# Splitting the two expert scatters of an item into steps of their own, with newly ordered ends and zero rows written region by region

### What does this kernel compute?

```python
# x: (32, 112, 256), ctx: (32, 375, 256), 16 heads of 16
x = x + tanh(g_xattn) * cross_attention(layernorm(x), ctx)
s = layernorm(x)
y = ln1(s + self_attention(s))                 # 32 items of 112 rows
gates = softmax(y @ gW + gb)                   # 8 experts
top2_scores, top2_idx = top_k(gates, 2)
w = (one_hot(top2_idx, 8) * top2_scores[..., None]).sum(1)
h = relu(einsum("nd,edf->enf", y, W1) + b1)    # 256 -> 512
ff = einsum("ne,end->nd", w, einsum("enf,efd->end", h, W2) + b2)
x = x + tanh(g_ffn) * ln2(y + ff)
```

### Which lines change?

`E.send` becomes `E.send0` and `E.send1`, one indirect DMA each. `E.send0` waits for the row itself, `E.send1` for its copy, and both for the row numbers. In `ORDER` the two stand side by side where `E.send` stood. `FIRST` and `LAST` are written anew in whole; in `LAST` the two sends of an item may stand apart. The zero rows of `sent`, written by 8 DMAs at the load of item 5, are written by one DMA at each of the loads of items 14 to 21.

```diff
--- before.py
+++ after.py
@@ -179,59 +179,60 @@
 PROBS = 4
 
 ORDER = [
-    "A.k0", "N.load+2", "N.ctx+2", "E.send-4", "M.max1-1", "F.aT-1", "A.k1", "M.max2-1", "E.copy-3", "E.aT-2",
-    "F.out-1", "B.s1-1", "F.shift-1", "E.oN-1", "F.load+3", "E.out-2", "C.qk0-1", "C.qk1-1", "F.norm-1", "M.max3-1",
-    "B.pv0-1", "B.pv1-1", "B.s2-1", "E.norm-2", "M.mT-1", "A.v0", "E.gate-2", "M.max0", "A.xT+1", "A.v1", "X.max",
-    "B.pv2-1", "D.pv-1", "E.pick-2", "F.res+1", "B.s0", "E.rank-2", "X.mT", "A.q+1", "C.bias-1", "C.v-1", "D.s",
-    "N.ln+1", "F.oN", "C.yT"]
+    "A.k0", "N.load+2", "N.ctx+2", "E.send0-4", "E.send1-4", "M.max1-1", "F.aT-1", "A.k1", "M.max2-1", "E.copy-3",
+    "E.aT-2", "F.out-1", "B.s1-1", "F.shift-1", "E.oN-1", "F.load+3", "E.out-2", "C.qk0-1", "C.qk1-1", "F.norm-1",
+    "M.max3-1", "B.pv0-1", "B.pv1-1", "B.s2-1", "E.norm-2", "M.mT-1", "A.v0", "E.gate-2", "M.max0", "A.xT+1", "A.v1",
+    "X.max", "B.pv2-1", "D.pv-1", "E.pick-2", "F.res+1", "B.s0", "E.rank-2", "X.mT", "A.q+1", "C.bias-1", "C.v-1",
+    "D.s", "N.ln+1", "F.oN", "C.yT"]
 
 FIRST = """
-    A.k0 N.ctx S.set S.mask A.k1 N.ln N.ln A.xT L.K A.k0 N.load A.q A.v0 A.xT N.load M.max0 L.Q A.q M.max1 A.k1 N.ctx
-    M.max2 L.V N.ln L.R A.v1 A.v0 L.B M.max3 A.v1 A.xT M.max0 M.mT A.k0 M.max1 W.gate0 B.s0 L.C0 A.v0 B.s1 L.C1 W.fold
-    M.max2 A.k1 M.max3 A.q B.s2 L.C2 M.mT L.C3 W.gate1 A.v1 B.s0 B.pv0 N.ln B.pv1 B.pv2 N.load N.load M.max0 A.xT A.k0
...
+    N.load N.ln A.xT S.set N.ctx A.k0 S.mask N.ln N.ln A.q A.k1 L.K A.xT A.k0 M.max0 A.k1 M.max1 A.xT L.B L.Q A.q
+    M.max2 A.v0 M.max3 A.q N.ln A.v1 N.ctx M.max0 M.mT A.v0 M.max1 F.res A.k0 N.load L.R M.max2 A.k1 B.s0 A.xT W.fold
+    A.v1 M.max3 W.gate0 N.load B.s1 M.mT A.v0 B.s2 B.pv0 W.gate1 M.max0 B.pv1 B.pv2 N.load M.max1 A.k0 B.s0 F.oN L.V
+    L.C0 L.C1 L.C2 L.C3 A.k1 N.ctx F.load N.ctx M.max2 F.aT A.q M.max3 F.out W.gate2 B.s1 B.pv0 M.mT A.v1 B.s2 C.yT
+    A.v0 F.norm F.load F.shift M.max0 A.k0 M.max1 B.pv1 B.pv2 N.ln B.s0 F.oN C.qk0 C.qk1 M.max2 A.xT A.v1 M.max3 F.aT
...
 LAST = """
-    C.bias N.ctx E.copy A.k0 M.max1 F.aT A.k1 B.s1 E.send E.aT A.v0 M.max2 B.pv0 B.pv1 M.max3 E.oN E.out B.s2 M.mT
-    F.out E.send C.qk0 M.max0 B.pv2 D.pv B.s0 F.oN A.k0 A.k1 E.norm M.max1 F.aT E.copy F.norm C.v B.s1 A.xT N.load
...
-    E.gate E.aT B.s2 E.pick F.norm F.res C.bias E.copy E.rank C.v E.out C.yT X.max E.norm F.load B.pv0 B.pv1 B.pv2 D.s
-    F.oN X.mT C.qk0 F.aT E.gate D.pv D.s E.send F.shift E.pick E.rank C.qk1 E.oN F.out X.max D.pv E.aT F.norm C.v E.oN
-    E.copy E.out C.yT X.mT E.norm C.qk0 C.qk1 C.bias E.copy E.gate E.aT E.send D.s E.pick C.v E.rank E.out X.max D.pv
-    E.oN X.mT E.send C.bias E.norm E.aT D.s E.gate E.out F.shift E.copy E.pick E.norm D.pv E.oN E.rank E.aT E.gate
-    E.pick E.send E.copy E.copy E.out E.rank E.norm E.gate E.send E.send E.pick E.rank""".split()
+    E.aT N.ctx B.pv0 M.max1 E.oN E.copy E.out B.s1 E.send0 E.send1 E.send0 E.send1 E.norm F.aT N.load N.load A.k0 A.k1
+    C.qk0 E.gate F.out B.s2 F.norm A.v0 M.max2 A.v1 F.shift C.bias M.max3 D.pv A.xT M.max0 M.mT E.aT C.qk1 M.max1
...
+    F.shift B.pv1 X.mT X.max C.yT E.rank C.bias C.bias B.pv2 D.s X.mT F.oN F.res E.norm C.qk0 C.qk1 E.gate E.pick D.pv
+    F.aT D.s E.rank E.oN F.out X.max F.norm D.pv E.send0 E.send1 E.aT E.oN E.out E.copy E.aT X.mT E.send0 C.v C.yT
+    C.qk0 E.norm E.gate E.out E.pick D.s E.send1 E.rank C.qk1 E.norm E.send0 E.send1 C.v F.shift D.pv X.max F.shift
+    E.copy E.oN X.mT E.gate E.aT C.bias E.pick D.s E.rank E.out E.norm D.pv E.oN E.copy E.gate E.send0 E.send1 E.send0
+    E.aT E.pick E.rank E.out E.copy E.copy E.norm E.gate E.pick E.send1 E.send0 E.send1 E.rank""".split()
 
 BEGIN, END = 10, 24
 
@@ -591,12 +592,12 @@
                 n = t.item("N")
                 if t.only != "N.load":
                     return
-                if n == 5:
-
+                if 14 <= n < 14 + E:
+
+                    e = n - 14
                     sp.wait_ge(rows_zeroed, 5)
-                    for e in range(E):
-                        sp.dma_start(io["sent"][e * REGION:e * REGION + P, :].rearrange("p (h d) -> p h d", h=2),
-                                     zero_row[:, :].unsqueeze(1).to_broadcast([P, 2, SENT // 2])).then_inc(margins_zeroed, DMA)
+                    sp.dma_start(io["sent"][e * REGION:e * REGION + P, :].rearrange("p (h d) -> p h d", h=2),
+                                 zero_row[:, :].unsqueeze(1).to_broadcast([P, 2, SENT // 2])).then_inc(margins_zeroed, DMA)
                 if n == 6:
                     sp.wait_ge(taken["W.gate"], 3)
                 if 6 <= n < 6 + E // 2:
@@ -711,15 +712,17 @@
                             pool.wait_ge(taken["E.out"], t.item("C", 1, -2))
                         pool.tensor_tensor(y_bias[:, t.slot("C", 3), :], y[:, k, :], bso[0:T, :],
                                            ALU.add).then_inc(y_biased, 1)
-                    elif step == "E.send":
-
-                        n, k = t.item("E"), t.slot("E")
-                        pool.wait_ge(xm_copied, t.item("E", 1, 1))
+                    elif kind_of(step) == "E.send":
+
+                        n, k, i = t.item("E"), t.slot("E"), index_of(step)
+                        if i == 0:
+                            pool.wait_ge(gained, t.item("E", 2, 2))
+                        else:
+                            pool.wait_ge(xm_copied, t.item("E", 1, 1))
                         pool.wait_ge(row_steps, t.item("E", 6, 6))
                         settled(pool, passed_pool)
-                        for i in range(TOP):
-                            pool.indirect_dma_start(out=io["sent"], out_offset=bass.IndirectOffsetOnAxis(
-                                ap=send_row[:, k, i:i + 1], axis=0), in_=xm[:, k, i, :], in_offset=None).then_inc(sent[k], DMA)
+                        pool.indirect_dma_start(out=io["sent"], out_offset=bass.IndirectOffsetOnAxis(
+                            ap=send_row[:, k, i:i + 1], axis=0), in_=xm[:, k, i, :], in_offset=None).then_inc(sent[k], DMA)
                     elif step == "F.norm":
                         invert(t, "F")
```

More of the change, by code:

```diff
@@ L181 @@
 ORDER = [
[4 rows of a table removed]
-    "N.ln+1", "F.oN", "C.yT"]
-FIRST = """
-    A.k0 N.ctx S.set S.mask A.k1 N.ln N.ln A.xT L.K A.k0 N.load A.q A.v0 A.xT N.load M.max0 L.Q A.q M.max1 A.k1 N.ctx
-    M.max2 L.V N.ln L.R A.v1 A.v0 L.B M.max3 A.v1 A.xT M.max0 M.mT A.k0 M.max1 W.gate0 B.s0 L.C0 A.v0 B.s1 L.C1 W.fold
-    M.max2 A.k1 M.max3 A.q B.s2 L.C2 M.mT L.C3 W.gate1 A.v1 B.s0 B.pv0 N.ln B.pv1 B.pv2 N.load N.load M.max0 A.xT A.k0
[L192 to L204, removed]
@@ L206 @@
-LAST = """
-    C.bias N.ctx E.copy A.k0 M.max1 F.aT A.k1 B.s1 E.send E.aT A.v0 M.max2 B.pv0 B.pv1 M.max3 E.oN E.out B.s2 M.mT
-    F.out E.send C.qk0 M.max0 B.pv2 D.pv B.s0 F.oN A.k0 A.k1 E.norm M.max1 F.aT E.copy F.norm C.v B.s1 A.xT N.load
[L209 to L229, removed]
-    E.gate E.aT B.s2 E.pick F.norm F.res C.bias E.copy E.rank C.v E.out C.yT X.max E.norm F.load B.pv0 B.pv1 B.pv2 D.s
-    F.oN X.mT C.qk0 F.aT E.gate D.pv D.s E.send F.shift E.pick E.rank C.qk1 E.oN F.out X.max D.pv E.aT F.norm C.v E.oN
-    E.copy E.out C.yT X.mT E.norm C.qk0 C.qk1 C.bias E.copy E.gate E.aT E.send D.s E.pick C.v E.rank E.out X.max D.pv
-    E.oN X.mT E.send C.bias E.norm E.aT D.s E.gate E.out F.shift E.copy E.pick E.norm D.pv E.oN E.rank E.aT E.gate
-    E.pick E.send E.copy E.copy E.out E.rank E.norm E.gate E.send E.send E.pick E.rank""".split()
[4 rows of a table added]
@@ new lines @@
+    "D.s", "N.ln+1", "F.oN", "C.yT"]
+FIRST = """
+    N.load N.ln A.xT S.set N.ctx A.k0 S.mask N.ln N.ln A.q A.k1 L.K A.xT A.k0 M.max0 A.k1 M.max1 A.xT L.B L.Q A.q
[3 more added lines that the diff above has]
+    A.v0 F.norm F.load F.shift M.max0 A.k0 M.max1 B.pv1 B.pv2 N.ln B.s0 F.oN C.qk0 C.qk1 M.max2 A.xT A.v1 M.max3 F.aT
+    C.v N.ctx X.max A.k1 N.load B.s1 M.mT F.res N.ln A.q F.out F.norm B.s2 A.v0 M.max0 A.xT N.ctx A.v1 M.max1 A.k0
+    M.max2 B.pv0 B.pv1 B.pv2 N.load B.s0 F.res F.oN A.v0 M.max3 N.ctx F.load F.aT N.ln A.v1 B.s1 X.mT F.res F.out
+    F.load A.k1 B.s2 M.mT A.q B.pv0 N.load N.load F.shift F.shift B.s0 C.yT F.norm B.pv1 B.pv2 D.s F.oN C.qk0 C.qk1
+    M.max0 D.pv A.xT M.max1 F.aT C.v X.max C.yT C.bias N.ctx C.bias B.pv0 M.max2 E.oN A.q N.ln B.s1 F.load F.out A.k0
+    N.load N.load F.load B.s2 X.mT C.qk0 C.qk1 M.max3 B.pv1 B.pv2 X.max A.xT A.k1 N.ctx D.s X.mT A.v0 D.s F.norm N.ln
+    M.mT N.ctx A.q C.v F.shift F.res B.s0 F.oN F.load A.v1 C.bias F.load D.pv M.max0 C.yT F.res A.k0 N.load N.ctx
+    M.max1 F.aT A.k1 M.max2 E.aT F.out B.s1 F.shift E.oN F.load E.out C.qk0 C.qk1 F.norm M.max3 B.pv0 B.pv1 B.s2
+    E.norm M.mT A.v0 E.gate M.max0 A.xT A.v1 X.max B.pv2 D.pv E.pick F.res B.s0 E.rank X.mT A.q C.bias C.v D.s N.ln
+    F.oN C.yT A.k0 N.load N.ctx M.max1 F.aT A.k1 M.max2 E.copy E.aT F.out B.s1 F.shift E.oN F.load E.out C.qk0 C.qk1
```

(29 more changed lines are left out.)

### What does the profiler show before the change?

How to read it: one execution, slowest core, us unless ns; L and a number is a source line. 1 busy time by engine, 2 the same in 40 slices (tenths; PEclk the granted TensorE clock), 3 DMA queues, 4 the chain that set the end, 5 groups by cost and what they waited for, 6 DMA issues and landing times. The chain is left out here.

```text
span 1145.5 us, 36035 instructions
## 1 busy us (share of the span) xinstructions
PE 1099.9 (96%) x12925; PEld 833.3 (73%) x12926; DVE 820.8 (72%) x2359; ACT 701.1 (61%) x1242; POOL 267.8 (23%) x372
## 2 busy tenths in 40 slices
PE   7999999999999999999999999999939999999976
PEld 4676766777777667777677766767728999999965
DVE  6565677777777777777687678878875666666646
ACT  4676777777777777777777777776723333333313
POOL 1010212222222222222212122222431222222224
PEclk9999999999999999999999999999978999999989
DMA  5323202231111111111111101010215322222237
GB/s 172 67 61 105 73 23 86 83 106 36 37 51 36 40 40 44 36 36 36 44 45 30 45 18 57 22 48 16 75 38 171 98 69 70 73 72 66 68 137 272
DMA packets 53550, 77.35 MB, mean 68 GB/s; under 512 B 10560, under 2 KB 37568, under 8 KB 53280
## 3 DMA queue, kind: packets, MB, share of 16 engines
q1 hardware_dynamic: 43392, 52.39, 16.2%
q0 software_dynamic: 6096, 15.66, 4.1%
q10 hardware_dynamic: 3920, 7.34, 1.9%
HBM read 51.32 MB, written 24.05 MB: 66 GB/s over the span
## 5 line engine op out<-in xcount | busy, mean ns | idle before, releaser
L774 ACT ACTIVATE probs<-quad 125x1792 f32<-125x1792 f32 (+1 forms) x128 | 213.2, 1665 | 101.3 <-PE quad L1317 101.0
L1044 DVE TENSOR_REDUCE row_max_A<-quad 112x2 f32<-112x750 f32 x128 | 120.3, 940 | 92.8 <-PE quad L1305 91.8
L852 ACT ACTIVATE scored_half<-quad 112x750 bf16<-112x750 f32 (+1 forms) x160 | 131.7, 823 | 46.3 <-PE quad L1305 46.1
L1495 PE MATMUL bank<-tile_inT,tile_w 128*128 128x128 f32 x1008 | 124.7, 277 | 0.2 <-ACT tile_w L884 0.2
L1046 DVE TENSOR_REDUCE row_max_A<-scored_half 112x2 f32<-112x750 bf16 x128 | 119.0, 929 | 3.4 <-ACT scored_half L852 2.8
L1495 PEld LDWEIGHTS bank<-tile_inT,tile_w 128*128 128x128 f32 x1008 | 119.3, 194 | 0.7 <-ACT tile_w L884 0.6
L1507 PE MATMUL quad<-output_w,hiddenT 128*128 x504 | 119.3, 380 | 0.1
L1305 PE MATMUL quad<-kT_A,qT_A 32*112 32x375 f32 x1024 | 115.1, 519 | 0.1
L1234 DVE TENSOR_SCALAR hiddenT<-bank,hidden_b 128x128 f32<-128x128 f32 x252 | 71.1, 344 | 52.1 <-PE bank L1495 50.7
L735 POOL DMA_INDIRECT kept_dram<-tile_out,take_back x63 | 61.2, 972 | 185.6 <-DVE tile_out L1255 181.6
L1295 PE MATMUL bank<-ctxT,wxk 128*128 128x375 f32 x256 | 94.6, 494 | 5.1 <-DMA columns<-in_columns_dram 4.9
(11 more groups left out here) (239 smaller groups left out, 1997.2 us busy)
## 6 DMA issues: line engine op xcount, KB each, us to landing
ctxT<-in_ctxT_dram SPq DMA_DIRECT2D x32, 375.0 KB, 3.5
tile_in<-sent_dram SPq DMA_DIRECT2D x63, 129.0 KB, 2.1
join_in<-kept_dram SPq DMA_DIRECT2D x14, 512.0 KB, 5.7
hidden_w<-in_hidden_w_dram SPq DMA_DIRECT2D x8, 512.0 KB, 4.5
output_w<-in_output_w_dram SPq DMA_DIRECT2D x8, 512.0 KB, 5.0
x_in<-in_x_dram SPq DMA_DIRECT2D x32, 112.0 KB, 2.4
x_res<-in_x_dram SPq DMA_DIRECT2D x32, 112.0 KB, 2.1
x_dram<-x_shift SPq DMA_DIRECT2D x32, 112.0 KB, 3.3
```

The source lines that it names most:

```text
L774: act.activation(probs[0:rows, t.buffer("probs", step), :, :], quad[0:rows, :, 0:U * T], ACT.Exp, scale=SCALE).then_inc(taken[kind_of(step ...
L852: act.activation(scored_half[:, t.buffer("half", step), 0:RT // 2 * n].rearrange("t (r s) -> t r s", s=n), quad[0:T, RT // 2:RT, 0:n], ACT ...
L1044: dve.tensor_reduce(row_max["A"][:, i:P // 2:ROWS], quad[0:T, 0:RT // 2, 0:S], AX_X, ALU.max).then_inc(taken[kind], 1)
L1495: mm = pe.matmul(hidden_bank[k][:, f * P:(f + 1) * P], tile_w[:, k, c, f * P:(f + 1) * P], tile_inT[:, k, c, :], start=c == 0, stop=c == D ...
```

### How fast was the old version?

| | |
|---|---|
| time, median of 3 | 1145.14 us (1143.59 to 1149.66) |
| profiled execution, its own time | 1147.2 us |
| span of its profile | 1145.5 us |
| TensorE matmul busy | 1099.9 us, 96% |
| VectorE busy | 820.8 us, 72% |
| ScalarE busy | 701.1 us, 61% |
| GpSimd busy | 267.8 us, 23% |
| 64 scatters to `sent`, busy on GpSimd | 62.8 us, mean 981 ns |
| first read of `sent` by the experts issued | 857.86 us |

### What happened to the run time?

New time over old: 1.0052, so slower.

The kernel after takes 1151.65 us (median of 10 runs, 1150.89 to 1153.86) against 1145.19 us for the kernel before (10 runs, 1143.59 to 1149.66): 6.46 us more, ratio 1.0052, 95% interval 1.004 to 1.0065. Its profiled execution took 1151.6 us with a span of 1149.8 us. The profiled execution of before was one of its slower ones (1147.2 us against a median of 1145.19), so the spans differ by only 4.3 us.

A forecast was written before the change was run, and what follows sets the result against it. TensorE was taken to bound the attention stage, so only the two ends could change: 1145.1 us + 0.5 (start) - 2.5 (before the experts), zero rows 0, gave 1143.1 us. Predicted 1143 us, range 1137 to 1149.

The forecast's parts named there:

- The end part: Before the experts, 840 to 860 us: fewer steps of items 29 and 30 between item 31's; 2.5 of 16.22 us idle TensorE saved.
- The start: First 10 us: input tile loaded first, TensorE begins with transposes that wait for the normalization; +0.5 us.
- The forecast of the first transpose: At the start: first transpose estimated near 6.3 us, 1.4 us later than TensorE's old beginning at 4.89 us.
- the later gap of 0.84 us before the transposes: At the start: closing this gap was to give back most of the 1.4 us later beginning.
- The middle: Attention stage, 200 to 300 us: TensorE busy for all 100.00 us, order old but for the split scatter; gives nothing.
- The split of the scatters: Last item's scatters before the experts: both halves still wait for the same row numbers, so the split saves nothing there.
- The new place of the zero rows: Transfers leave the early stage for a stretch where TensorE waits for no DMA: 0 us.
- The way to a slower end: Start: item 0's maxima behind item 1's transposes and keys, bubbles of 6 to 8 us, about 1151 us; slower by over 0.5%: 0.12.

### Why was the prediction wrong?

The forecast was 1143.1 us, a small gain: a start 0.5 us later and an end part 2.5 us shorter. The time was 1151.65 against 1145.19 us. Two terms of the sum failed, the end with a wrong sign and the start with a wrong size. The main cause of the loss is the new order of the steps in the end list, at 3.0 us, and the second is the new order in the start list, at 2.3 us. Together they are 5.4 of the 6.46 us, and the rest is within the uncertainty of the measurements.

**The end part, forecast at -2.5 us, was +3.0 us.** With the new end list alone the kernel took 1149.18 us, where before took 1146.14. The forecast said that the new order would shorten the last item's chain, by fewer steps of items 29 and 30 in its way. It looked at how much TensorE idles there (16 us) and took a share of it, without reading in the new list where the steps of item 31, the last, stand. VectorE now gets the row maxima of item 31's self attention behind the norm of item 29 instead of ahead of it, and TensorE gets their score matmuls behind two more steps. The maxima start at 835.34 us, and at 833.75 us with the old end list in the same kernel. Of these 1.6 us 0.3 had been there in the middle, between the two executions, and 1.3 us are of the end list. That the whole end list costs 3 us is measured; that these steps are the ones follows from the traces and was not tested alone. With only the last 62 steps put back in their old order the kernel took 1149.74 us, 1.9 us less than the kernel after by the medians and 2.4 us by the ratios to the kernel before. So these steps carry about two thirds of the end's loss or more. What is left to the steps before them, about 1 us or less, stays open: a run with the last 165 steps in the old order took 1152.91 us, but the joined lists had 2 us of idle TensorE of their own.

**The granted clock multiplied it.** The matmuls behind the late maxima ran at the lower level, 1.2 GHz. Windows of the kernel after:

```profile
836.00:840.00 4.00, 1.83 (x23) 1.16 (x23) 3.75 (x11) 1.44 (x7) 2.56 (x4) 1.00 0.20 59
840.00:844.00 4.00, 3.13 (x30) 2.20 (x34) 2.84 (x14) 1.61 (x1) 0.48 (x1) 0.56 0.20 58
...
848.00:852.00 4.00, 2.37 (x7) 1.26 (x6) 2.75 (x16) 1.13 (x5) 0.85 (x1) 0.50 0.10 31
```

and of the same kernel with the old end list:

```profile
836.00:840.00 4.00, 2.88 (x27) 1.74 (x27) 3.67 (x15) 2.00 (x3) 1.32 (x3) 1.00 0.17 52
840.00:844.00 4.00, 2.04 (x40) 1.64 (x40) 3.54 (x18) 1.33 (x6) 0.56 (x1) 0.85 0.00 0
```

Before the fall TensorE had been busy for only 1.83 of 4 us, with the old end list for 2.88, and there the clock fell later (0.85, and 0.50 from 844 us on). TensorE with the old end list, the transpose of item 31's maxima, the output product of item 30 and the product of item 31 with its values:

```profile
835.98 0.29 PE L1415 MATMUL bank<-ident,row_max_C 112*128 112x112 f32 x1 [0.57 <-DVE row_max_C L1060]
...
838.22 1.14 PE L1445 MATMUL bank<-wso,attT_E 128*112 128x264 f32 x4
840.12 0.97 PE L1331 MATMUL bank<-probs,values_C 112*32 112x112 f32 x32 [0.75 <-issue]
```

and the output product of item 30 in the kernel after, which the product with the values had to wait for:

```profile
841.00 2.07 PE L1445 MATMUL bank<-wso,attT_E 128*112 128x264 f32 x4
```

From the start of the transpose to the end of item 31's output product it took 851.17 - 837.57 = 13.60 us, and 10.88 us with the old end list: 2.7 us more. Three groups on that path took 2.07 + 1.72 + 1.07 us at the lower level, where they took 1.14 + 0.97 + 0.62 us: 2.1 us, so most of the 2.7 us is the clock. The last two groups ran at the lower level with either list. 0.65 us came back further on: from the end of the output product to the last ranking matmul it took 855.47 - 851.17 = 4.30 us after and 4.95 us with the old end list (5.86 us in the profile of before), since less of item 30 is in the way. That was the gain the forecast had in mind; it exists and is smaller than the loss. The sum, 1.3 + 2.7 - 0.65 us, is 3.3 us by the traces, against 3.0 us by the times.

The clock alone is not the cause, because the first 1.3 us arose while it stood at 1.00 in both. The kernel before had dips too: in its profile the clock was 0.65 between 836 and 840 us and 1.00 between 840 and 844. The Trainium skill, page "TensorE: Matmul & The Clock Gate", Part 1, says that the array runs at 1.2 GHz when it idles and at 2.4 GHz when busy; the fall behind 1.83 of 4 us agrees, and a dip to 0.94 between 30 and 60 us, with TensorE busy for 29.60 of 30 us, does not.

**The start, forecast at +0.5 us, was +2.3 us.** With the old end list and the new start the kernel took 1148.48 us against 1146.14. The forecast of the first transpose was good (6.3 us; it came at 6.16), 1.3 us behind the old first matmul. What failed is the step that closing the later gap of 0.84 us before the transposes would give most of that back. That gap did close. But over the first 120 us TensorE idles 8.4 us in the kernel after and 7.3 us in the run with the new end alone, which has the old start and an equal clock: 1.1 us more, with a wait for context of 0.87 us at 28.85 us among them. Another 0.7 us comes from a first stretch at half rate, which the new order fills with 12 projection matmuls and two transposes (2.87 + 1.76 + 0.60 us against 1.44 + 1.04 + 0.41 at full rate, 2.3 us lost) and the old one with 8 (4.54 us in that run against 2.88, 1.7 us lost). That makes 1.8 of the 2.1 us that the traces show at equal clock. The order behind the first steps was not tested apart: with the first keys moved ahead of the transposes TensorE began at 5.20 us, and the kernel took 1154.51 us.

**What held.** The middle gave nothing, as forecast. The split of the scatters changed nothing that can be seen: GpSimd is busy with them for 63.1 us against 62.8, and with the two scatters of an item side by side everywhere the kernel after took 1151.26 us. The new place of the zero rows cost nothing above 0.4 us: an item was 0.45 us late ahead of that stretch and 0.37 us behind it.

**The way to a slower end** was named at 1151 us, close to the time, but that is luck: it was to come from bubbles of 6 to 8 us at the start alone, and the start gave only 2.3 us.

### What carries over to other kernels?

In a part where one item's chain of small steps sets the end, look in the new order of each engine for what stands ahead of the last item's steps, first on the engine that is hardly ever idle there (here VectorE, busy for 3.75 of 4 us). Idle time of TensorE says how much could be gained and nothing about the sign. Measure each end by putting the other back: here they lost 2.3 and 3.0 us. Before two traces are subtracted, compare the granted clock window by window and the own times of the executions with the medians. Here one dip to 0.94 in one window hid 1.6 us of the loss.

### What did the runs show that was not expected?

- In the first 10 us the row of the clock reads 1.00, but four matmuls of 375 columns took 2.87 us where four of the same took 1.44 us from 11.15 us on: half rate, not shown in the clock's column. With the first matmul at 5.20 us and stops of 0.30 and 0.54 us behind it, the same four still took 2.73 us at 11.32 us. The Trainium skill, page "TensorE: Matmul & The Clock Gate", under "HAM trace caveats", warns that the events of the clock are not to be trusted one by one; here the durations of equal matmuls told more.
- The clock also dips in the middle of nearly full work. Between 30 and 60 us one execution read 0.94 and another 1.00, with the same start list and TensorE busy for 29.60 of 30 us in both, and item 4 is 1.64 us later in the former. This may be a part of the spread of 1143.59 to 1149.66 us of one and the same kernel, which was not tested.
